# B and C rows in four groups of 32 PSUM partitions, and three merged pairs of states a chunk

**Trace summary.** How to read it: one execution, slowest core, us unless ns; L and a number is a source line. 1 busy time by engine, 2 the same in 40 slices (tenths; PEclk the granted TensorE clock), 3 DMA queues, 4 the chain that set the end, 5 groups by cost and what they waited for, 6 DMA issues and landing times.

```text
span 1426.5 us, 23438 instructions
## 1 busy us (share of the span) xinstructions
PE 1358.4 (95%) x8598; PEld 1075.7 (75%) x8628; DVE 1012.5 (71%) x1358; ACT 880.9 (62%) x1459; POOL 904.1 (63%) x578
## 2 busy tenths in 40 slices
PE   8899999999999999989899999999999999999988
PEld 4444559999999988956677777777777678678777
DVE  7755543322332353488998999999989989989897
ACT  4211121111111133489999989999999999999983
POOL 4222211222222211369999999999999999999995
PEclk9999999999999999999999999999999999999999
DMA  9921126766776756232332533524433523523542
GB/s 298 400 94 59 59 82 234 267 245 247 268 255 245 267 198 222 93 87 75 96 91 67 128 94 88 131 64 119 105 95 91 130 71 91 133 75 94 129 96 68
DMA packets 57762, 205.18 MB, mean 144 GB/s; under 512 B 6575, under 2 KB 32815, under 8 KB 48822
## 3 DMA queue, kind: packets, MB, share of 16 engines
q1 hardware_dynamic: 42358, 146.55, 29.4%
q0 software_dynamic: 15296, 57.19, 17.5%
HBM read 141.78 MB, written 31.00 MB: 121 GB/s over the span
## 4 chain that ended last, share of the span: by engine, by line
PE 60%; POOL 23%; DVE 7%; issue 6%; ACT 2%; DMA 2%; POOLq 0%; DVEq 0%; ACTq 0%
POOL hst L731 18%; PE bank L1654 17%; PE bank L1599 9%; PE bank L1667 8%; PE bank L1821 5%; PE bank L1708 3%; PE bank L1841 3%; DVE hst L1497 2%; PE bank L1738 2%; POOL xpad L674 2%; PE bank L1700 2%; POOL dbuT L695 2%; PE bank L1719 2%; PE bank L1829 2%; PE bank L1629 2%
## 5 line engine op out<-in xcount | busy, mean ns | idle before, releaser
L1497 DVE TENSOR_TENSOR_SCAN hst<-dA,carry,bank 128x512 f32<-128x512 f32 x512 | 631.6, 1269 | 61.8 <-PE bank L1821 39.8
L731 POOL TENSOR_TENSOR hst<-hst,c_bc 128x2048 f32<-128x2048 f32 x127 | 582.3, 4614 | 17.1 <-POOL carry L726 3.0
L938 ACT ACTIVATE dA<-delta,negA 128x512 f32<-128x512 f32 x512 | 354.1, 713 | 9.1 <-DVE hst L1497 8.8
L1821 PEld LDWEIGHTS bank<-ident,dbuT 128*128 128x128 f32 x2048 | 241.6, 141 | 146.5 <-issue 65.6
L1821 PE MATMUL bank<-ident,dbuT 128*128 128x128 f32 x2048 | 310.6, 276 | 33.3 <-DVE hst L1497 29.4
L927 ACT ACTIVATE dbuT<-duT,bT 128x512 f32<-128x512 f32 x382 | 269.3, 712 | 7.0 <-PE bank L1821 7.0
L1654 PEld LDWEIGHTS bank<-f_sb,w_gu 128*128 128x128 f32 x2240 | 256.1, 192 | 5.3 <-issue 2.9
L1654 PE MATMUL bank<-f_sb,w_gu 128*128 128x128 f32 x2240 | 256.9, 275 | 0.7 <-ACT f_sb L795 0.7
L1841 PE MATMUL bank<-ident,hst 128*128 128x128 f32 x1520 | 209.5, 274 | 3.8 <-POOL hst L731 2.9
L659 POOL TENSOR_TENSOR x_sb<-x_sb,neg_half 128x1 f32<-128x1 f32 x35 | 22.7, 648 | 274.5 <-DVE x_sb L1281 274.5
L1841 PEld LDWEIGHTS bank<-ident,hst 128*128 128x128 f32 x1520 | 174.9, 142 | 6.0 <-POOL hst L731 4.1
(11 more groups left out here) (218 smaller groups left out, 1703.9 us busy)
## 6 DMA issues: line engine op xcount, KB each, us to landing
w_gu<-in_w_gu SPq DMA_DIRECT2D x35, 2048.0 KB, 7.4
c_bc<-c_rows SPq DMA_DIRECT2D x64, 512.0 KB, 4.2
hst<-hst POOLq DMA_DIRECT2D x31, 1024.0 KB, 9.1
sorted_x<-sg_a SPq DMA_DIRECT2D x12, 387.0 KB, 12.0
x_sb<-sorted_x SPq DMA_DIRECT2D x35, 129.0 KB, 7.2
x_sb<-in_x SPq DMA_DIRECT2D x8, 512.0 KB, 7.2
w_d<-in_w_d SPq DMA_DIRECT2D x1, 4096.0 KB, 20.3
x_mix<-x_sb SPq DMA_DIRECT2D x1, 4096.0 KB, 30.8
```

The source lines that it names most:

```text
L731: pool.tensor_tensor(h[:], h[:], c, ALU.mult).then_inc(hc_ready, 1)
L938: act.activation(dA[:, at % DA_BUFS, :], delta[q % B][:, d, :], ACT.Exp, scale=negA[:, d, n:n + 1]).then_inc(dA_ready, 1)
L1497: v.tensor_tensor_scan(h[:, d, :], dA[:, at % DA_BUFS, :], bank[4 + u % 2][:], carry1[q % B][:, n, d:d + 1], ALU.mult, ALU.add).then_inc(s ...
L1821: ins = pe.transpose(bank[4 + u % 2][:, i * P:(i + 1) * P], dbuT[(DS * q + n) % DBU_BUFS][:, i, d * P:(d + 1) * P], ident[:])
```

**Timings so far.**

| | before |
|---|---|
| time, median of 3 runs (lowest to highest) | 1426.78 us (1424.15 to 1427.94) |
| the profiled execution: time, span | 1428.33 us, 1426.5 us |
| PE busy | 1358.4 us, 95% |
| VectorE (DVE) busy | 1012.5 us, 71% |
| ScalarE (ACT) busy | 880.9 us, 62% |
| GpSimd (POOL) busy | 904.1 us, 63% |
| merges by DMA, `hst<-hst` | 31 of 1024 KB, 9.1 us from issue to landing |
| chain that ended last, by engine | PE 60%, POOL 23%, DVE 7%, issue 6% |

**Reference program.**

```python
x_dbl = einsum('bdl,ed->ble', xc, W_x)            # 128 + 16 + 16 columns
dt, Bm, Cm = split(x_dbl, [DT_RANK, DT_RANK + D_STATE], axis=-1)
delta = softplus(einsum('blr,dr->bdl', dt, W_dt) + b_dt)
A = -exp(A_log)
def step(state, inp):                             # state: 512 channels x 16
    d_t, b_t, c_t, u_t = inp
    state = exp(d_t[..., None] * A) * state + (d_t * u_t)[..., None] * b_t[:, None, :]
    return state, einsum('bdn,bn->bd', state, c_t)
y = (ys + D * xc) * silu(z)
out = einsum('bdl,ed->ble', y, W_out) + b_out
```

**Patch.** B and C are made by 16 matmuls, each with the 32 columns of W_x that hold B and C and with 128 tokens, into four groups of 32 partitions of one bank. All 16 stand in slot 32. The copy to `bc_rows` takes 128 columns instead of 512, one transpose turns what four turned, and the C rows are stored by four DMAs. The merge of state 5 with state 4 is left out in every chunk; state 4 is added by PE in slots 31 to 34, and state 5 in the slots where the merged pair stood before.

```diff
-PE_BC = (30, 31, 32, 34)
+PE_BC = 32
...
-MERGES = {1: 0, 5: 4, 9: 8, 13: 12}
-LAST_MERGES = {1: 0, 5: 4, 9: 8}
+MERGES = {1: 0, 9: 8, 13: 12}
+LAST_MERGES = {1: 0, 9: 8}
...
             def store_c(c):
                 wait_freed(sp, c - 1, "BC")
-                sp.dma_start(c_rows[c:c + 1, :, :], bc_rows[P - DS:P, :]).then_inc(c_stored, 16)
+                for i in range(TPC):
+                    rows = bc_rows[i * 2 * DS + DS:(i + 1) * 2 * DS, 0:P]
+                    sp.dma_start(c_rows[c, :, i * P:(i + 1) * P], rows).then_inc(c_stored, 16)
...
             def bc(t):
                 wait_full(v, t, "BC")
-                wait_past(v, c_stored, 16 * (t + 1))
-                is_freed(v.tensor_copy(bc_rows, place(t, "BC")[:]), t, "BC")
+                wait_past(v, c_stored, 16 * TPC * (t + 1))
+                is_freed(v.tensor_copy(bc_rows[:, 0:P], place(t, "BC")[:, 0:P]), t, "BC")
...
-            def low_rank(t, name, lo, n, d):
+            def dt_part(t, d):
...
+            def bc(t):
+                pe.wait_ge(xc_ready, DB * (t + 1) + DB)
+                M = claim(t, "BC")
+                for d in range(DB):
+                    for i in range(TPC):
+                        ins = pe.matmul(M[i * 2 * DS:(i + 1) * 2 * DS, 0:P], w_x[:, d, DR:], xc[:, d, i * P:(i + 1) * P],
+                                        start=(d == 0), stop=(d == DB - 1))
+                is_full(ins, t, "BC")
...
             def turn_b(t):
                 wait_freed(pe, t, "BC")
                 M = claim(t, "BT")
-                for i in range(TPC):
-                    ins = pe.transpose(M[:, i * P:(i + 1) * P], bc_rows[:, i * P:(i + 1) * P], ident[:])
-                is_full(ins, t, "BT")
+                is_full(pe.transpose(M[:, 0:P], bc_rows[:, 0:P], ident[:]), t, "BT")
...
-                if q + 1 < CHUNKS and u in PE_BC:
-                    low_rank(q, "BC", XR - P, P, PE_BC.index(u))
+                if q + 1 < CHUNKS and u == PE_BC:
+                    bc(q)
```

More of the change, by code:

```diff
@@ L140 @@
 WHOLE = [max(at for (chunk, n, d), at in ADDED.items() if chunk == q) for q in range(CHUNKS)]
-CLAIMED = {"DT": PE_DT[0], "BC": PE_BC[0], "BT": PE_BT}
+CLAIMED = {"DT": PE_DT[0], "BC": PE_BC, "BT": PE_BT}
 for h in range(2):
@@ L542, in store_c @@
                 wait_freed(sp, c - 1, "BC")
-                sp.dma_start(c_rows[c:c + 1, :, :], bc_rows[P - DS:P, :]).then_inc(c_stored, 16)
+                for i in range(TPC):
+                    rows = bc_rows[i * 2 * DS + DS:(i + 1) * 2 * DS, 0:P]
+                    sp.dma_start(c_rows[c, :, i * P:(i + 1) * P], rows).then_inc(c_stored, 16)
             def load_c(q, m):
-                sp.wait_ge(c_stored, 16 * q + 16)
+                sp.wait_ge(c_stored, 16 * TPC * (q + 1))
                 wait_past(sp, hc_ready, DS * q + 2 * m - 2)
@@ L586, in _ @@
                     if m == 6 and q + 2 < CHUNKS:
-                        sp.wait_ge(c_stored, 16 * (q + 2))
+                        sp.wait_ge(c_stored, 16 * TPC * (q + 2))
                         load_xn(q + 2)
@@ L848, in bc @@
                 wait_full(act, t, "BC")
-                wait_past(act, c_stored, 16 * (t + 1))
-                is_freed(act.copy(bc_rows, place(t, "BC")[:]), t, "BC")
+                wait_past(act, c_stored, 16 * TPC * (t + 1))
+                is_freed(act.copy(bc_rows[:, 0:P], place(t, "BC")[:, 0:P]), t, "BC")
             def turn_y(t, d):
@@ L1346, in bc @@
                 wait_full(v, t, "BC")
-                wait_past(v, c_stored, 16 * (t + 1))
-                is_freed(v.tensor_copy(bc_rows, place(t, "BC")[:]), t, "BC")
+                wait_past(v, c_stored, 16 * TPC * (t + 1))
+                is_freed(v.tensor_copy(bc_rows[:, 0:P], place(t, "BC")[:, 0:P]), t, "BC")
             def turn_b(t):
                 wait_full(v, t, "BT")
-                rows = place(t, "BT")[:].rearrange("p (t n) -> p t n", n=P)
+                rows = place(t, "BT")[:, 0:P].rearrange("p (t n) -> p t n", n=2 * DS)
                 if t == CHUNKS - 2:
-                    v.tensor_copy(c_last[:], rows[:, :, P - 1]).then_inc(c_turned, 1)
-                is_freed(v.tensor_copy(bT[(t + 1) % B][:], rows[:, :, P - 2 * DS:P - DS]), t, "BT")
+                    v.tensor_copy(c_last[:], rows[:, :, 2 * DS - 1]).then_inc(c_turned, 1)
+                is_freed(v.tensor_copy(bT[(t + 1) % B][:], rows[:, :, 0:DS]), t, "BT")
             def result(t, h):
@@ L1736, in low_rank @@
                     pe.wait_ge(xc_ready, DB * (t + 1) + DB)
-                M = claim(t, name) if d == 0 else place(t, name)
-                ins = pe.matmul(M[0:n, :], w_x[:, d, lo:lo + n], xc[:, d, :], start=(d == 0), stop=(d == DB - 1))
+                M = claim(t, "DT") if d == 0 else place(t, "DT")
+                ins = pe.matmul(M[:], w_x[:, d, 0:DR], xc[:, d, :], start=(d == 0), stop=(d == DB - 1))
                 if d == DB - 1:
-                    is_full(ins, t, name)
+                    is_full(ins, t, "DT")
+            def bc(t):
[6 more added lines that the diff above has]
+                is_full(ins, t, "BC")
             def dt(t, d):
@@ L1789, in slot @@
                 if q + 1 < CHUNKS and u in PE_DT:
-                    low_rank(q, "DT", 0, DR, PE_DT.index(u))
+                    dt_part(q, PE_DT.index(u))
                 if q + 1 < CHUNKS and u in PE_DL:
@@ L1875, in prologue @@
                 if (j, k) == (29, 1):
-                    low_rank(-1, "DT", 0, DR, 0)
-                    low_rank(-1, "DT", 0, DR, 1)
+                    dt_part(-1, 0)
+                    dt_part(-1, 1)
                 if (j, k) == (29, 3):
-                    low_rank(-1, "DT", 0, DR, 2)
-                    low_rank(-1, "DT", 0, DR, 3)
+                    dt_part(-1, 2)
+                    dt_part(-1, 3)
                 if (j, k) == (31, 0):
@@ L1886, in prologue @@
                     dt(-1, 3)
-                if (j, k) == (31, 3):
-                    low_rank(-1, "BC", XR - P, P, 0)
-                    low_rank(-1, "BC", XR - P, P, 1)
                 if (j, k) == (32, 0):
-                    low_rank(-1, "BC", XR - P, P, 2)
-                    low_rank(-1, "BC", XR - P, P, 3)
+                    bc(-1)
                 if (j, k) == (32, 3):
```

**Effect.** The kernel needs nearly the same time, 0.21% less.

| | before | after |
|---|---|---|
| time, median of 20 runs (lowest to highest) | 1426.92 us (1424.15 to 1429.01) | 1424.01 us (1420.64 to 1425.76) |
| the profiled execution: time, span | 1428.33 us, 1426.5 us | 1422.44 us, 1420.6 us |
| PE busy | 1358.4 us | 1351.7 us |
| VectorE, ScalarE, POOL busy | 1012.5, 880.9, 904.1 us | 1011.4, 880.1, 898.4 us |
| merges by DMA | 31 | 23 |

The ratio after to before is 0.9979, with a 95% interval of 0.9973 to 0.9985: 2.9 us less.

The account below looks back on a forecast made before the run. PE (45.6 us) and POOL (55.0 us) in turn were taken to set the 100.6 us chunk period. With -2.4 us at the ends and nothing in between, the forecast was 1425 us with rounding, range 1418 to 1433.

Parts of the forecast that it names:

- The merge of 5 with 4 lies in PE's stretch, and its 1.2 us become a longer wait: Middle chunks: the 1.2 us POOL saves per chunk without this merge turn into a longer wait for the delta.
- PE's stretch: Part of a steady chunk, 45.6 us, where waits run through PE until the next chunk's first delta lets POOL go on.
- The first and the last chunk keep 1.2 us each: End chunks: the last, and perhaps the first, keep the saving of the omitted merge, some 1.2 us each.
- the sum of -2.4 us: Whole kernel: 2.4 us less at the first and last chunks together, nothing in between, giving 1425 us with rounding.
- If the four groups work at once the product drops towards 0.9 us: B and C product in one slot: 16 short matmuls fall from 3.44 towards 0.9 us; PE does about 1 us less.
- If the short matmuls run one after another, a burst of 3.5 us costs each of seven chunks 1 us, 1432 us: Slot 32, strongest opposing case: scans stall, POOL catches up, about 1 us per chunk less the 2.4; no separate chance given.
- The added sums stand behind the delta and only eat VectorE's lead: After slot 31: four state sums, 1.76 us of PE a chunk, change only VectorE's lead over POOL.
- POOL's own stretch: Part of a steady chunk, 55.0 us, where waits run through POOL; the merges after states 9 and 13 lie there.

**Why the time came out as forecast, and which step was missing.**

**The outcome.** The kernel took 1424.0 us after 1426.9 us, ratio 0.9979 (0.9973 to 0.9985); 1425 us and no difference over 0.3% had been forecast. The main cause that the runs show is one stretch that the forecast did not name, the lead-in. While the first layer's experts end, PE works without a gap, and the B and C rows of the first chunk are made between their matmuls. There the product and the turn shrank from 3.44 + 0.44 us to 1.01 + 0.11 us, and the stretch from 14.68 to 12.13 us. With the new product in the lead-in alone the kernel took 1425.2 us beside 1426.55 us, ratio 0.9989 (0.998 to 0.9998), and the trace has the same 12.13 us. By the medians that is 1.3 of the 2.9 us; the interval reaches from 0.3 to 2.9 us, so whether the lead-in is half of the gain or nearly all of it is open. With the new product everywhere and all four merges it took 1424.1 us beside 1426.0 us, ratio 0.9983 (0.9974 to 0.9992): most of the gain comes without leaving out any merge.

**"The merge of 5 with 4 lies in PE's stretch, and its 1.2 us become a longer wait": right.** POOL's wait for the first delta grew from 0.98 to 2.03 us, and the six periods between the first deltas of the chunks add up to 605.6 us after 606.1 us. With the merge put back in the six middle chunks alone the time was 1423.5 us, ratio 0.998, that of the changed kernel.

**"The first and the last chunk keep 1.2 us each": not borne out.** In the profiled executions the first chunk is 1.7 us shorter from its first merge to the first delta product. But a kernel with the same first chunk had the old length: what differs is whether a dip of the granted clock to its lower level, 0.50, falls where PE has gaps or where it is full. In the last chunk, from the first delta product before it to the end, four kernels with this merge took 153.8, 152.6, 152.5 and 153.4 us (the last without the merge of 9 with 8), and three without it 151.9, 153.2 and 153.6 us. Two executions of one code there, 151.9 and 153.2 us, lie 1.3 us apart, which hides 1.2 us; whether the last chunk gains is open. That the sum of -2.4 us came near the measured -2.9 us is luck: it had terms that no run bears out, and the lead-in's 2.5 us was missing in it. It was also rounded the wrong way: 1426.8 less 2.4 is 1424.4 us, and with 7 us added 1431.4 us, where the forecast has 1425 and 1432.

**"If the four groups work at once the product drops towards 0.9 us": right.** It took 1.01 us. The price of the old product, four matmuls of 0.86 us, had been read from rows of the dt product, which has the same shape; the B and C product of the kernel before has it too, 1.71 us for two in the lead-in. With the same 16 matmuls ordered so that neighbours write the same group it took 2.39 us and the kernel 1433.7 us, ratio 1.0054 (1.004 to 1.0068). The Trainium skill says the same (TensorE: Matmul & The Clock Gate, "Packing small matmuls"): matmuls of few columns that land in different column groups run at once. The trace agrees, with 1.01 against 2.39 us for 32 records.

**"If the short matmuls run one after another, a burst of 3.5 us costs each of seven chunks 1 us, 1432 us": right in the price, wrong in the size of the burst.** With the 16 matmuls ordered so that one group follows the other a chunk took 1.0 us more in the mean, and the kernel 1433.7 us. The burst was 2.4 us, so a microsecond of it costs more than had been thought: it pushed the second delta back by 1.4 us.

**"The added sums stand behind the delta and only eat VectorE's lead": true only together with the cheap product.** With three merges and the old product the kernel was slower, 1429.1 us, ratio 1.0022 (1.0013 to 1.0031), and 0.5 us a chunk longer; POOL stood 0.74 us for a scan ahead of state 1 of the next chunk. The two parts don't add: with the merges alone +3.1 us, with the product alone -1.9 us, together -2.9 us. The product's saving of 2.8 us of PE a chunk (3.44 - 1.01 + 0.33) is worth little by itself in the middle chunks, 605.3 after 606.1 us for six periods, and pays for the sums.

**How tight the balance is.** With the merge of 9 with 8 left out instead, which lies in POOL's own stretch, the time was 1422.5 us, ratio 0.9976, which can't be told from the change's 0.9979; each chunk gained 0.35 us, not 1.2, and POOL then waited 1.06 us for a scan. The chain of waits then passes through PE, ScalarE and VectorE in place of POOL; which of their queues holds the scans back was not taken apart.

**What to carry to other kernels.**

Ask of an operation not only what it costs in the steady loop but in which other stretches it is run: here the one copy in the lead-in took 2.5 us off that stretch and, alone, 1.3 us off the median time, and the seven in the loop went mostly into paying for other work. When engines alternate on the chain, a saving on one is worth only the lead of the next, a few tenths of a microsecond here, so price it against the smallest lead behind it and not against the stretch. Before two profiled executions are subtracted, put their granted clocks side by side.

**What the runs showed of the hardware.**

- A packet of 32 records of 128 rows, 32 columns and 128 moving columns in f32 takes 1.01 us, 32 ns a record, when matmuls that follow one another write different groups of 32 partitions, and 2.39 us, 75 ns a record, when they write the same one. The records have a median length of 273 ns in both. In the first case they begin in fours, 7 ns apart, with 89 ns to the next four; in the second, 109 ns apart at the start and at the end of the packet, with some closer together between. The full-width matmul of 512 columns took 0.86 us for two records, 430 ns each.
- A packet in four groups between full-width transposes cost no gap that the trace shows: the transposes behind it started 1.01 us after its first record.
- After gaps of PE the granted clock fell to the lower level for about 3 us in the first chunk of all eight profiled executions. Where the dip fell, ending about 7 us or 1 to 2 us ahead of the first merge, changed between two kernels with the same code there and went with 1.7 us of the span.
- Runs of one kernel are faster where the mean granted clock is higher. Of 25 runs of the kernel before on one chip, the nine with a mean granted clock of 0.996 took 1426.9 us in the mean, the eight with 0.998 took 1426.0 us and the six with 0.999 took 1425.4 us. Beside runs of the same clock the kernel with the new product alone is 2.8 us faster (1424.1 after 1426.9 us at 0.996) and 3.0 us (1423.0 after 1426.0 us at 0.998).
